# Layer-norm statistics of an attention output taken in two parts: the first three head groups' 96 columns apart from the last 32

### What does this kernel compute?

```python
# x: (8, 512, 128); _layernorm over the 128 channels
x = x + _layernorm(_L0_attn_ref(_layernorm(x), ...))
x = x + _layernorm(_L0_ffn_ref(_layernorm(x), ...))
x = x + _layernorm(_L1_attn_ref(_layernorm(x), ...))   # the change is at the end of this line
x = x + _layernorm(_L1_ffn_ref(_layernorm(x), ...))

def _L1_attn_ref(x, Wq, bq, Wk, bk, Wv, bv):           # 16 heads of 8 channels, causal
    q, k, v = ...                                      # x W + b
    attn = softmax((q k^T + mask) / sqrt(8))
    return (attn v).reshape(b, s, 128)

def _layernorm(x, eps=1e-05):
    m, v = mean(x), var(x)
    return (x - m) / sqrt(v + eps)
```

### What was edited?

The division of the first three groups is followed by `bn_stats` over their 96 channels, for tiles 0 and 1 ahead of the copy of the last group's first half, and for tiles 2 and 3 behind that copy. Behind each half's division of the last group only its 32 channels go through `bn_stats`. `bn_aggr` then merges two sets of six values per tile, from a new buffer. One wait is added, for VectorE's own first division.

```diff
--- before.py
+++ after.py
@@ -159,7 +159,7 @@
         x, xn = sb("x", [P, T, D]), sb("xn", [P, T, D])
         xT = sb("xT", [P, S])
 
-        st, mv = sb("st", [P, T, 6]), sb("mv", [P, 2, T, 2])
+        st, mv, st_parts = sb("st", [P, T, 6]), sb("mv", [P, 2, T, 2]), sb("st_parts", [P, T, 2, 6])
         rstd = sb("rstd", [P, 2, T])
         shift_of = sb("shift_of", [P, T])
 
@@ -1035,11 +1035,11 @@
             def stats(rows, t):
                 return step.mark(nc.vector.bn_stats(out=st[:, t, :], in_=rows(t)))
 
-            def moments(after, tiles, needs):
+            def moments(after, tiles, needs, statistics=st):
 
                 dve.wait_ge(d_step, needs)
                 for t in range(tiles.start, tiles.stop):
-                    last = nc.vector.bn_aggr(out=mv[:, after, t, :], in_=st[:, t, :])
+                    last = nc.vector.bn_aggr(out=mv[:, after, t, :], in_=statistics[:, t])
                 last.then_inc(n_var, 1)
                 norms[0] += 1
                 return norms[0]
@@ -1257,15 +1257,24 @@
             dve.wait_ge(a_av, G - 1)
             nc.vector.tensor_copy(oT[:, 0, :], ps[:, 6, :]).then_inc(a_ot, 1)
             divide(range(G - 1), slice(0, T), 7, 1)
+            heads_out = lambda t: ao[:, t, :]
+            last_heads = (G - 1) * HG * HD
+
+            def stats_of_heads(half, part, heads):
+                for t in (2 * half, 2 * half + 1):
+                    last = step.mark(nc.vector.bn_stats(out=st_parts[:, t, part, :], in_=ao[:, t, heads]))
+                return last
+
+            dve.wait_ge(a_on, 1)
+            stats_of_heads(0, 0, slice(0, last_heads))
             dve.wait_ge(a_av, G)
             nc.vector.tensor_copy(oT[:, 1, 0:S // 2], ps[:, 6, 0:S // 2]).then_inc(a_ot, 1)
-            heads_out = lambda t: ao[:, t, :]
+            stats_of_heads(1, 0, slice(0, last_heads))
 
             def moments_of_half(half):
                 divide((G - 1,), HALVES[half], LAST_TURNED_IN[half], 2 + half)
                 dve.wait_ge(a_on, 2 + half)
-                stats(heads_out, 2 * half)
-                return moments(1, HALVES[half], stats(heads_out, 2 * half + 1))
+                return moments(1, HALVES[half], stats_of_heads(half, 1, slice(last_heads, D)), st_parts)
 
             a, b = HALVES
             norm0 = moments_of_half(0)
```

### What did one profiled run look like?

How to read it: one execution, slowest core, us unless ns; L and a number is a source line. 1 busy time by engine, 2 the same in 40 slices (tenths; PEclk the granted TensorE clock), 3 DMA queues, 4 the chain that set the end, 5 groups by cost and what they waited for, 6 DMA issues and landing times.

```text
span 110.1 us, 2053 instructions; the slowest of 8 cores (109.5 to 110.1 us)
## 1 busy us (share of the span) xinstructions
PE 97.7 (89%) x730; PEld 55.0 (50%) x730; DVE 71.2 (65%) x225; ACT 58.5 (53%) x112; POOL 33.3 (30%) x87
## 2 busy tenths in 40 slices
PE   5999898879995999799999999999897979999910
PEld 2368453529884563345456335433263536647900
DVE  0624399398898719999879857900065880799480
ACT  2400363393884459800059746848693475558181
POOL 3198021800001370000005513506355218592000
PEclk9999999999999999999999999999999999999998
DMA  2999999999400007826711503500000000000003
GB/s 65 159 283 331 289 324 351 345 330 346 189 1 6 0 6 228 153 79 177 157 24 22 162 31 79 146 0 2 0 0 6 0 0 0 0 0 0 6 0 95
DMA packets 4801, 12.09 MB, mean 110 GB/s; under 512 B 781, under 2 KB 3063, under 8 KB 4535
## 3 DMA queue, kind: packets, MB, share of 16 engines
q1 hardware_dynamic: 4485, 11.82, 37.1%
q10 hardware_dynamic: 306, 0.14, 0.4%
HBM read 10.61 MB, written 1.31 MB: 108 GB/s over the span
## 4 chain that ended last, share of the span: by engine, by line
PE 64%; DVE 18%; ACT 11%; issue 3%; POOL 1%; ACTq 0%; DVEq 0%
PE banks L610 60%; DVE mx L1255 4%; ACT probs L556 4%; DVE st L1036 3%; PE banks L725 2%; DVE prod L1085 2%; DVE x L1077 2%; PE banks L635 1%; DVE mv L1042 1%; ACT wdnT L491 1%; DVE xn L1114 1%; ACT logs L447 1%; ACT x L604 1%; ACT probs L494 1%; DVE part L1100 1%
## 5 line engine op out<-in xcount | busy, mean ns | idle before, releaser
L1255 DVE TENSOR_REDUCE mx<-banks 128x1 f32<-128x512 f32 (+3 forms) x44 | 25.2, 633 | 4.0 <-PE banks L610 3.6
L556 ACT ACTIVATE probs<-banks 128x1024 f32<-128x1024 f32 x20 | 19.8, 1022 | 13.9 <-PE banks L610 13.5
L610 PE MATMUL banks<-idle 128*128 128x512 bf16 x80 | 24.0, 414 | 1.5 <-DVE idle L1141 1.2
L399 POOL TENSOR_SCALAR_AFFINE_SELECT probs<-probs 128x256 f32<-128x256 f32 (+1 forms) x21 | 8.8, 441 | 28.7 <-ACT probs L556 28.3
L610 PE MATMUL banks<-k_in_group,q_in_place 128*128 128x512 bf16 (+3 forms) x64 | 16.5, 303 | 0.8 <-DVE mx L1255 0.4
L610 PE MATMUL banks<-Q,K 73*128 73x384 bf16 (+2 forms) x64 | 13.6, 301 | 0.2 <-issue 0.2
L610 PEld LDWEIGHTS banks<-idle 128*128 128x128 bf16 x80 | 7.8, 103 | 9.4 <-issue 1.7
L610 PE MATMUL banks<-probs,V 128*32 128x256 f32 (+3 forms) x144 | 11.1, 410 | 0.6 <-POOL probs L399 0.5
L610 PE MATMUL banks<-causal,ident 128*128 128x128 bf16 (+1 forms) x52 | 11.6, 231 | 0.0
L610 PEld LDWEIGHTS banks<-k_in_group,q_in_place 128*128 128x128 bf16 x64 | 5.6, 97 | 7.7 <-DVE mx L1255 5.2
L610 PE MATMUL banks<-xT,p 128*128 128x256 f32 (+2 forms) x24 | 9.3, 509 | 0.1
(11 more groups left out here) (149 smaller groups left out, 153.7 us busy)
## 6 DMA issues: line engine op xcount, KB each, us to landing
TW1T<-in_TW1T SPq DMA_DIRECT2D x1, 2048.0 KB, 19.3
TW2T<-in_TW2T SPq DMA_DIRECT2D x1, 2048.0 KB, 23.3
p<-in_p SPq DMA_DIRECT2D x2, 704.0 KB, 10.7
Q<-q_parts SPq DMA_DIRECT2D x12, 96.0 KB
K<-k_parts SPq DMA_DIRECT2D x12, 96.0 KB
p<-in_p SPq DMA_DIRECT2D x1, 828.0 KB, 12.9
k_parts<-qkp SPq DMA_DIRECT2D x2, 256.0 KB, 3.6
p<-in_p SPq DMA_DIRECT2D x1, 448.0 KB, 7.3
```

The lines of the kernel that those rows point to most:

```text
L399: last = nc.gpsimd.affine_select(out=diagonals, in_=diagonals, pattern=[[0, diagonals.shape[1]], [1, P]], base=0, channel_multiplier=-1, c ...
L556: nc.scalar.activation(probs[:, g % 2, 2 * j:2 * j + 2, :], ps[:, bank:bank + 2, :], ACT.Exp, scale=SCALE)\
L610: return nc.tensor.matmul(o, lhsT, rhs, start=start, stop=stop, **kw)
L1255: nc.vector.tensor_reduce(out=mx[:, first:first + heads, t], in_=scores, op=ALU.max, axis=AX_X)\
```

### How fast was the old version?

| | |
|---|---|
| time, median of 2 runs | 111.94 us (111.92 to 111.97) |
| the profiled execution's own time | 111.91 us |
| its span on the slowest core | 110.1 us (all cores 109.5 to 110.1) |
| granted TensorE clock, eight cores | 0.989 to 0.997 |
| busy: PE, DVE, ACT, POOL | 97.7, 71.2, 58.5, 33.3 us |
| chain that ended last, by engine | PE 64%, DVE 18%, ACT 11% |
| chain, 84.37 to 89.80 us | on DVE, with gaps of 0.02 to 0.06 us |
| chain, last pieces before 84.37 us | POOL masks 82.42 to 82.84, PE from 82.89 |
| POOL's masks in the trace | seven, until 84.11 us |

### Did it help?

Change in run time: -0.30%.

The kernel with the change took 111.79 us against 112.01 us for the kernel before, medians of runs on the same chips; the ratio is 0.9970, with a 95% interval from 0.9960 to 0.9979. That is 0.3% faster, clear of noise and far inside 2%. The two medians are over all 29 and 30 executions, of which four and six fell into a slower state; the ratio compares the others alone, which is why it is not 111.79 / 112.01. The profiled execution took 111.83 us, its span 110.0 us.

A forecast was written before the change was run, and what follows sets the result against it. VectorE alone was taken to set the pace from 84.37 us to TensorE's transposes at 89.80, apart from short gaps. Gains of 0.06 + 0.17 = 0.23 us took 111.94 to 111.71 us, expected between 111.45 and 111.98.

The forecast's parts named there:

- the moved work costs nothing: Two pairs of 96-column reductions fit VectorE's waits of 0.67 and 0.56 us, even at 0.49 a pair, for free.
- The saving of a pair: Behind the last group's divisions, 96 fewer columns per statistic save 0.18 us a pair; aggregation adds 0.01 a half.
- The first half's saving mostly lost to the transposes: Second half's reciprocal needs transposes ending at 85.85 us, so it starts at 85.89, not 85.95: 0.06 of 0.17 us gained.
- The second half's saving kept: Behind the second half's statistics there is only VectorE work, so its 0.17 us stays.
- The way to the other side: VectorE's reads slow GpSimd's masking, or the first 96-column pair overruns 0.67 us and delays the copy: 112.1 us.
- The sum: Both halves' gains at the end of the kernel: 0.06 + 0.17 = 0.23 us, from 111.94 to 111.71, 0.2%.

### Why was the prediction right?

**The main cause.** The kernel became 0.3% faster because the statistics of the layer norm (`bn_stats`, called reductions here) over 96 of its 128 channels left the one stretch where VectorE sets the end, and went into waits of VectorE for TensorE. From the first three groups' reciprocals to the next layer norm's output, that stretch went from 8.90 to 8.62 us, 0.28 shorter, on every core. Of this 0.25 is the moved work; 0.03 comes from another row, was not forecast and is told below. With the same two-part statistics, but all of them behind the divisions of the last head group, it was 9.13 us, longer than with no change at all.

**That the moved work costs nothing: right.** The prediction put a pair of 96-channel reductions into each of two waits of 0.67 and 0.56 us. The pairs took 0.42 and 0.41; waits of 0.21 and 0.24 us remained, and the first half's reciprocal came 2.85 or 2.86 us behind the start of the stretch on all cores, before and after. With all four in front of the copy it still came 2.85 or 2.86 us behind.

**The saving of a pair: nearly right.** For each half (two tiles) the prediction took 0.18 us off the pair of reductions that stays behind the last division, by the price of multiplications, and added 0.01 us for the aggregation (`bn_aggr`), which now merges twelve values instead of six. The groups by form, first of the kernel before, then of the changed one (count | busy us, mean ns of one):

```profile
L1036 DVE BATCH_NORM_STATS2 st<-ao 128x6 f32<-128x128 f32 x4 | 1.0, 285 | 0.1
...
L1042 DVE BATCH_NORM_AGGREGATE mv<-st 128x2 f32<-128x6 f32 x4 | 0.5, 166 | 0.1
```

```profile
L1265 DVE BATCH_NORM_STATS2 st_parts<-ao 128x6 f32<-128x96 f32 x4 | 0.8, 250 | 0.0
...
L1265 DVE BATCH_NORM_STATS2 st_parts<-ao 128x6 f32<-128x32 f32 x4 | 0.6, 185 | 0.1
L1042 DVE BATCH_NORM_AGGREGATE mv<-st_parts 128x2 f32<-128x12 f32 x4 | 0.6, 182 | 0.1
```

A reduction fell from 285 to 185 ns, 100 instead of the 90 reckoned, and the pair from 0.49 to 0.29 us. The 100 ns are 1.04 ns a channel. The Trainium skill, "VectorE: DVE Perf Modes", section "Specifications", gives this engine 0.96 GHz; an estimate from that, at one element a cycle, is 1.04 ns, and the trace agrees. The aggregation's price was put too low: 16 ns more for each and 0.03 us for a pair (0.25 to 0.28), not 0.01. The two errors nearly cancel: VectorE's own work became 0.19 us shorter in the first half and 0.18 in the second (both below), against 0.17 forecast.

**The first half's saving mostly lost to the transposes: right, and it was the step that mattered for the size.** The prediction let the first half keep only 0.06 of its 0.17 us, because the second half's reciprocal also needs TensorE's second pair of transposes. It took the 0.04 us from the transposes' end to the reciprocal from the first half. In the kernel before, these transposes and the last accumulator read of the first half:

```profile
83.89 0.44 PE L909 MATMUL banks<-ident,p 128*128 128x128 f32 x2
...
85.95 0.08 DVE L1085 DVE_READ_ACCUMULATOR prod<-ao,xn 128x1 f32 x1
```

With the change VectorE starts the last accumulator read of the first half at 85.96, 1.39 us behind the first half's reciprocal at 84.57. Before, the second half's reciprocal started with that read, 1.58 behind. So 0.19 us were saved, but TensorE's second pair of transposes ends at 85.60 + 0.44 = 86.04, and the second reciprocal starts at 86.08. It is 1.51 behind the first, 0.07 earlier than before, and the other 0.12 us of the saving is lost to the wait for TensorE. The chain that ended last in the changed kernel shows the same: it now comes to VectorE only here, where before it was on VectorE from 84.37 us on, with gaps of up to 0.09. So a further saving on VectorE ahead of this point would be worth nothing until the transposes come earlier; this is read from the rows and was not run.

```profile
85.60 0.45 PE banks L909 x2
...
86.08 0.22 DVE orec L1239
```

With the statistics of the first half alone in two parts the stretch was shortened by 0.07 us, against the 0.06 predicted.

**The second half's saving kept: right, and the 0.04 us on top are mostly something else.** Behind the second half's statistics there is only VectorE's own work, so its 0.17 us was to stay whole. The piece from its reciprocal to the next layer norm became 0.21 us shorter with the change, and the stretch 0.22 with this half alone in two parts. Shorter statistics give 0.20, and the dearer aggregation takes 0.02 back, which leaves 0.18. The other 0.03 comes from the residual sum further on, whose pair of rows shrank from 0.64 to 0.61. In the kernel before:

```profile
87.83 0.64 DVE L1077 SCALAR_TENSOR_TENSOR x<-ao,rstd,x 128x128 f32<-128x128 f32 x2
87.86 0.20 POOL L337 TENSOR_TENSOR shift_of<-mv,rstd 128x2 f32<-128x2 f32 x1 [1.10 <-ACT rstd L448]
```

and in the changed one:

```profile
87.78 0.61 DVE L1077 SCALAR_TENSOR_TENSOR x<-ao,rstd,x 128x128 f32<-128x128 f32 x2
87.83 0.35 POOL L337 TENSOR_TENSOR shift_of<-mv,rstd 128x2 f32<-128x2 f32 x1 [1.04 <-ACT rstd L448]
```

Here GpSimd's small subtraction meets VectorE's sum, and the rows read as if one of the two paid. Before, it starts 0.02 to 0.03 us behind the sum and VectorE's pair takes 0.63 or 0.64 on all eight cores; with the change it starts 0.04 to 0.05 behind, GpSimd takes 0.35 or 0.36, and VectorE's pair 0.60 or 0.61. VectorE is the one on the chain here, so the change gained these 0.03 us by luck; they are no part of the forecast mechanism. With only the first half in two parts the old pattern stayed; with only the second half, with all statistics behind the divisions, and with all four 96-channel reductions ahead of the copy, the new one came. That the meeting itself is the reason was not isolated.

**The way to the other side: it did not happen.** It said that VectorE's new reads might slow GpSimd's masks, or that the first pair might overrun its wait. The masks, in the kernel before and in the changed one:

```profile
L406 POOL TENSOR_SCALAR_AFFINE_SELECT probs<-probs 128x256 f32<-128x256 f32 x6 | 2.3, 408 | 0.8 <-ACT probs L556 0.5
```

```profile
L406 POOL TENSOR_SCALAR_AFFINE_SELECT probs<-probs 128x256 f32<-128x256 f32 x6 | 2.3, 406 | 0.8 <-ACT probs L556 0.6
```

They took 408 ns before and 406 after, and the last ended 2.60 us behind the start of the stretch in both. The overrun would have needed more than four reductions, for four did not delay the transposes.

**The sum.** Predicted were 0.06 + 0.17 = 0.23 us and 111.71 us. The traces show 0.07 + 0.21 = 0.28; the medians differ by 0.22, the ratio gives 0.24 to 0.45 us of 112.01, and the time is 111.79. So the sum was 0.05 us too small: 0.01 in the first half, 0.01 in the second, and 0.03 from the luck above. The time came out 0.08 above the forecast all the same, because the kernel before measured 112.01 us in these runs and not the 111.94, from two runs, that the forecast started from.

### What carries over to other kernels?

A normalization's statistics need not wait for the last channels: where the rows come in pieces, reduce the early pieces in a wait that the same engine has anyway, and merge. In parts the work is dearer, 0.60 to 0.61 us against 0.49 for two tiles here, so it pays only if the early parts leave the chain: with them on it, the stretch was 0.24 us longer than with no change. Price each saving up to the next thing that can end last: of two savings of nearly the same size, the one whose next step could move up only 0.07 us, to another engine's result, kept 0.07 us of 0.19, and the one with only its own engine's work behind it kept all.

### What was not expected of the hardware?

- Rows of independent instructions on VectorE overlap in the record: with four reductions in a row ahead of it, the copy started 0.09 us before the recorded end of the reductions in front of it. Whether work fits into a wait is judged by when the next row starts, here some 0.09 us more room than recorded lengths suggest.
- When GpSimd's subtraction of two values started 0.04 to 0.05 us behind VectorE's sum it took 0.35 us instead of 0.20, and when 0.02 to 0.03 behind, the sum's pair took 0.03 us longer. The Trainium skill, "SBUF — State Buffer", section "SBUF: two separate sides", says that a VectorE operation with two SBUF inputs and a GpSimd operation that reads SBUF exclude each other, and that the one that starts first goes on. The longer GpSimd rows agree; in the kernel before, VectorE's row was recorded as the first and still was the one that grew, by 0.03 us, so the recorded starts do not settle who was first there.
